# A wider ring of PSUM banks for the second scores, tiled last outputs and a reordered first batch in an attention and expert kernel

**Profiler page.** One profiled execution on the slowest core, in us unless ns is written; L12 is line 12 of the kernel. 1 busy time (PEld: TensorE's weight loads), 2 busy tenths in 40 slices (PEclk: granted clock), 3 DMA queues, 4 the chain that ended last, 5 costly groups with the idle time before them and its releaser, 6 DMA issues.

```text
span 499.8 us, 9450 instructions
## 1 busy us (share of the span) xinstructions
PE 451.6 (90%) x3311; PEld 249.6 (50%) x3311; DVE 349.3 (70%) x757; ACT 286.2 (57%) x547; POOL 255.8 (51%) x430
## 2 busy tenths in 40 slices
PE   7786899999987799999988999999799999999784
PEld 3343444554543344555554566565566465764242
DVE  6678687676588968877977787667675766667351
ACT  1423477666763457666757766558464656555441
POOL 5204364343451278777784336556454737456540
PEclk9898899999997989999999999999899999999669
DMA  8370355532222333444456258256445627243390
GB/s 222 110 146 5 117 160 149 153 102 70 70 73 78 100 94 95 127 121 138 123 154 169 72 157 213 58 143 165 106 106 153 160 67 183 75 86 62 87 258 23
DMA packets 63545, 59.35 MB, mean 119 GB/s; under 512 B 10322, under 2 KB 51974, under 8 KB 63498
## 3 DMA queue, kind: packets, MB, share of 16 engines
q1 hardware_dynamic: 55648, 54.99, 38.6%
q0 software_dynamic: 6656, 3.38, 5.4%
q10 hardware_dynamic: 1194, 0.38, 0.3%
HBM read 34.57 MB, written 26.90 MB: 123 GB/s over the span
## 4 chain that ended last, share of the span: by engine, by line
PE 66%; DVE 13%; ACT 7%; issue 7%; DMA 3%; POOL 2%; SPq 1%; POOLq 0%; DVEq 0%; ACTq 0%
PE bank L1190 14%; PE bank L1171 11%; PE bank L1151 10%; PE bank L1236 6%; PE bank L1228 5%; PE bank L1111 4%; DVE rmax L578 4%; PE bank L1156 4%; ACT probs L1032 3%; PE bank L1133 2%; PE bank L1118 2%; PE bank L1210 2%; PE bank L1358 1%; DVE dsp L449 1%; PE bank L1127 1%
## 5 line engine op out<-in xcount | busy, mean ns | idle before, releaser
L578 DVE TENSOR_REDUCE rmax<-bank 128x1 f32<-128x384 f32 (+3 forms) x352 | 213.5, 635 | 95.0 <-PE bank L1156 93.6
L1032 ACT ACTIVATE probs<-bank 128x512 f32<-128x512 f32 x320 | 185.5, 602 | 140.1 <-PE bank L1171 116.1
L856 POOL TENSOR_SCALAR_AFFINE_SELECT probs<-probs 128x256 f32<-128x256 f32 (+1 forms) x250 | 102.7, 528 | 162.0 <-ACT probs L1032 161.4
L1151 PE MATMUL bank<-K,Q 72*128 72x512 bf16 (+3 forms) x512 | 125.9, 304 | 12.1 <-DVE rmax L578 11.2
L1171 PE MATMUL bank<-Q,K 74*128 74x512 bf16 (+3 forms) x512 | 126.1, 310 | 10.6 <-ACT probs L1032 9.9
L1156 PE MATMUL bank<-maskb,identb 128*128 128x128 bf16 (+2 forms) x352 | 86.9, 247 | 0.0
L1190 PE MATMUL bank<-probs,vaug 128*32 128x512 f32 (+3 forms) x1024 | 82.4, 466 | 1.3 <-POOL probs L856 1.3
L1171 PEld LDWEIGHTS bank<-Q,K 74*128 74x128 bf16 x512 | 45.1, 100 | 74.8 <-ACT probs L1032 33.8
L826 POOL DMA_INDIRECT slot_rows<-xrow,slot x64 | 63.9, 998 | 22.5 <-issue 17.3
L1151 PEld LDWEIGHTS bank<-K,Q 72*128 72x128 bf16 x512 | 43.1, 99 | 42.0 <-DVE rmax L578 20.3
L1190 PEld LDWEIGHTS bank<-probs,vaug 128*32 128x32 f32 x1024 | 31.6, 115 | 52.1 <-issue 42.6
(11 more groups left out here) (142 smaller groups left out, 436.4 us busy)
## 6 DMA issues: line engine op xcount, KB each, us to landing
Q<-q_dram SPq DMA_DIRECT2D x31, 288.0 KB
K<-k_dram SPq DMA_DIRECT2D x93, 96.0 KB
o_dram<-osb SPq DMA_DIRECT2D x28, 256.0 KB, 4.5
q_dram<-parts SPq DMA_DIRECT2D x8, 384.0 KB
k_dram<-parts SPq DMA_DIRECT2D x24, 128.0 KB
ffn_rows<-w2s SPq DMA_DIRECT2D x9, 256.0 KB, 3.6
slot_rows<-w2s SPq DMA_DIRECT2D x8, 264.0 KB, 4.3
dsp<-slot_rows SPq DMA_DIRECT2D x8, 264.0 KB, 3.6
```

The lines of the kernel that those rows point to most:

```text
L578: v.tensor_reduce(rmax[:, j % 2, :].rearrange("p (h t) -> p h t", t=TS)[:, heads[0]:heads[-1] + 1, qt], bank_a[n % 3][:, 0:len(heads) * ke ...
L856: p.affine_select(out=tile, in_=tile, compare_op=ALU.is_ge, fill=0.0, base=0, pattern=[[0, tiles], [1, P]], channel_multiplier=-1).then_in ...
L1032: a.activation(probs[:, j % 2, u * 512:(u + 1) * 512], bank_b[u % 2][:], ACT.Exp, scale=SCALE).then_inc(s["exp_done"], 1)
L1151: t.matmul(bank[:, i * keys:(i + 1) * keys], Q[0:MROW, j, h, qt * P:(qt + 1) * P], K[0:MROW, j, h, 0:keys], start=(i == 0), stop=False, sk ...
```

**Timings so far.**

| what | value |
|---|---|
| median of 3 runs (lowest, highest) | 502.9 us (502.53, 509.58) |
| the profiled execution: time, span | 502.17 us, 499.8 us |
| busy: PE, DVE, ACT, POOL | 451.6, 349.3, 286.2, 255.8 us |
| PE busy in 45 to 60 us, granted clock | 10.34 of 15 us, 0.77 |
| PE busy in 160 to 210 us, granted clock | 44.67 of 50 us, 0.91 |
| PE busy in 210 to 260 us, granted clock | 45.54 of 50 us, 1.00 |
| PE busy in 440 to 470 us, granted clock | 26.41 of 30 us, 0.94 |
| PE busy in 470 to 485 us, granted clock | 13.14 of 15 us, 0.61 |
| PE busy in 485 to 500 us, granted clock | 8.53 of 15 us, 0.94 |
| PE waits for the exponential ahead of second scores, 165 to 285 us | 5.7 us, 12 times |
| last exponential ends | 484.93 us |

**Task.**

```python
xn = layernorm(x)                              # (8, 512, 128)
q, k = rope(heads(xn @ Wq)), rope(heads(xn @ Wk)); v = heads(xn @ Wv)
attn = softmax(where(causal, q @ k.T / 8 ** 0.5, -inf))
a = merge(attn @ v) @ Wo
logits = relu(xn @ rw1 + rb1) @ rw2 + rb2
vals, ids = top_k(logits, 2); p = softmax(vals)
pos = rank of each pick within its expert; keep = pos < 512
disp[ids, pos] += xn * keep
eo = relu(disp @ ew1 + eb1) @ ew2 + eb2
out = x + a + sum over both picks of eo[ids, pos] * p * keep
```

**Change tried.** Four things change together. Between routers and experts (quads 8 to 15) the second scores rotate over four banks, the two of before and banks 6 and 7; from quad 29 on over three. In quads 29 to 31 TensorE adds the mask, as in quads 8 to 14. The last quad's outputs are weighed, copied, turned, scaled, turned back, projected, added and stored in four tiles of 128 queries; the projection of the batch before it and two additions of expert rows come later in the last quad. In the first batch, VectorE's rotary products and moments move between the placing copies, and the second root of GpSimd goes behind six wider copies that replace eighteen.

```diff
-    WARM = 16
+    WARM = (16, 4)
-    MASKED_BY_PE = range(8, 15)
-    FFN_AT = [(2, 0), (2, 2), (2, 4), (2, 8), (3, 0), (3, 1), (3, 7), (3, 8)]
+    UNSHARED = range(8, EXPERT_AT[0] // NU)
+    LAST_EXPERT = 28
+    MASKED_BY_PE = [*range(8, 15), 29, 30, 31]
+    FFN_AT = [(2, 0), (2, 2), (2, 4), (2, 8), (3, 0), (3, 1), (3, 9), (3, 10)]
...
+        def ring(g):
+            if g in UNSHARED:
+                return (3, 4, 6, 7)
+            return (3, 4, 6) if g > LAST_EXPERT else (3, 4)
+        b_banks, b_before, taken_last = [], [], {}
+        for n in range(NU * QUADS * B):
+            i = ring(n // NU)[n % len(ring(n // NU))]
+            b_banks.append(banks[i])
+            b_before.append(taken_last.get(i, -1))
+            taken_last[i] = n
...  (VectorE, first batch)
+            ropes_first(1, 0, bank_proj, bank_misc)
             for m in range(1, len(LED), 2):
...
+                if m == 1:
+                    moments(2)
             for a in range(NA):
                 rowmax(0, 0, a)
+                if a == 3:
+                    normalise(2)
...
             negate(0, 0)
-            for w in range(2):
-                ropes_first(1, w, bank_proj, bank_misc)
-            moments(2)
+            ropes_first(1, 1, bank_proj, bank_misc)
             for a in range(AHEAD):
                 rowmax(0, 1, a)
-                if a == 2:
-                    normalise(2)
             for b in range(B):
                 body(b)
-            scale_o(2)
-            scale_o(3)
-            finish_add(B - 1)
+            for t in range(3):
+                scale_tile(t)
+            add_tile(0)
+            scale_tile(3)
+            for t in range(1, TS):
+                add_tile(t)
...  (TensorE)
             def scores_b(b, j, u):
                 n = NU * (QUADS * b + j) + u
-                at_least(pe, s["exp_done"], n - 1)
+                at_least(pe, s["exp_done"], b_before[n] + 1)
                 if u == 0:
                     pe.wait_ge(m_loaded[j], 16 * (b + 1))
+                    if QUADS * b + j == UNSHARED[0]:
+                        pe.wait_ge(s["counts_copied"], 1)
+                        pe.wait_ge(s["hid_relu"], HJ * B)
+                    if QUADS * b + j == LAST_EXPERT + 1:
+                        pe.wait_ge(s["eo_biased"], E)
...
-            for kt in range(TS):
-                weigh_v(B - 1, 3, kt)
-            turn_o(2)
-            turn_o(3)
-            pe.wait_ge(s["o_scaled"], QUADS)
-            for i in range(TS):
-                ins = t.transpose(bank_proj[:, i * P:(i + 1) * P], otok[:, i * P:(i + 1) * P], ident[:])
-            ins.then_inc(s["ot_ready"], 1)
-            project_o(B - 1)
+            def weigh_tile(i):
+                pe.wait_ge(s["exp_done"], NU * (QUADS * B - 1) + (8, 9, NU, NU)[i])
...
+                for kt in range(i + 1):
+                    for h in range(4):
+                        at, w = PIECE[h, kt]
+                        at += (i - kt) * P
+                        ins = t.matmul((bank_o, bank_misc)[i % 2][VW * h:VW * h + VW, 0:P], vaug[:, QUADS - 1, kt, h, :],
+                                       probs[:, 1, at:at + P], start=(kt == 0), stop=(kt == i), skip_group_check=True)
+                ins.then_inc(s["tile_weighed"], 1)
...
+            weigh_tile(0)
+            weigh_tile(1)
+            turn_tile(0)
+            weigh_tile(2)
+            turn_tile(1)
+            turn_back(0)
+            weigh_tile(3)
+            turn_tile(2)
+            turn_back(1)
+            project_tile(0)
+            turn_tile(3)
+            turn_back(2)
+            project_tile(1)
+            turn_back(3)
+            project_tile(2)
+            project_tile(3)
```

More of the change, by code:

```diff
@@ L204, in build @@
             dT_ready dT_copied eh_ready eh_relu eo_ready eo_biased eo_ready_out eo_added weighing
-            ffn_added out_stored o_turned o_recip o_scaled ot_ready ot_copied""".split():
+            ffn_added out_stored o_turned o_recip o_scaled
+            tile_weighed tile_copied tile_turned tile_recip tile_scaled ot_ready ot_copied tile_projected tile_added""".split():
             s[name] = sem(name)
@@ L410, in _ @@
                 body(b)
-            for b in range(B):
+            for b in range(B - 1):
                 store_out(b)
-            sp.wait_ge(s["out_stored"], 16 * B)
+            for t in range(TS):
+                sp.wait_ge(s["tile_added"], t + 1)
+                i = (B - 1) * TS + t
+                sp.dma_start(ot[:, i, :], rest[:, i, :]).then_inc(s["out_stored"], 16)
+            sp.wait_ge(s["out_stored"], 16 * (B - 1 + TS))
         @block.vector
@@ L604, in finish_add @@
                 dve.wait_ge(s["out_ready"], b + 1)
-                if is_last(b):
-                    dve.wait_ge(s["ffn_added"], B)
                 r = res[:, b * S:(b + 1) * S]
-                v.tensor_tensor(r, bank_o[:], r, ALU.add).then_inc(s["res_added"], 1)
+                v.tensor_tensor(r, (bank_misc if b == B - 2 else bank_o)[:], r, ALU.add).then_inc(s["res_added"], 1)
             def add_ffn(b):
@@ L627, in scale_o, with scale_tile, add_tile @@
                                 turned[:, :, :, 0:DK], rec.broadcast_to([P, TS, 4, DK]), ALU.mult).then_inc(s["o_scaled"], 1)
+            def scale_tile(t):
+                turned = bank_a[t % 2][:, 0:P].rearrange("p (h r) -> p h r", h=4)
+                rec = o_rec[:, 4 * t:4 * t + 4].rearrange("p (h r) -> p h r", h=4)
+                dve.wait_ge(s["tile_turned"], t + 1)
+                if t == 0:
+                    dve.wait_ge(s["o_scaled"], QUADS - 1)
+                v.reciprocal(rec, turned[:, :, DK:DK + 1]).then_inc(s["tile_recip"], 1)
+                dve.wait_ge(s["tile_recip"], t + 1)
+                v.tensor_tensor(otok[:].rearrange("p (t h d) -> p t h d", t=TS, h=HEADS)[:, t, 12:16, :],
+                                turned[:, :, 0:DK], rec.broadcast_to([P, 4, DK]), ALU.mult).then_inc(s["tile_scaled"], 1)
+            def add_tile(t):
+                dve.wait_ge(s["tile_projected"], t + 1)
+                if t == 0:
+                    dve.wait_ge(s["ffn_added"], B)
+                r = res[:, (B - 1) * S + t * P:(B - 1) * S + (t + 1) * P]
+                v.tensor_tensor(r, bank_b[t % 2][:, 0:P], r, ALU.add).then_inc(s["tile_added"], 1)
             def weigh(e):
@@ L729, in body @@
                                 scale_o(j - 2)
+                            if j == 3 and a == 10:
+                                scale_o(2)
                         if b > 0:
@@ L734, in body @@
                                 finish_norm(b - 1)
-                            if (j, a) == (3, PROJECT + 2):
+                            if (j, a) == (3, 8 if last else PROJECT + 2):
                                 finish_add(b - 1)
@@ L880, in _ @@
             root(0)
-            keep_xn(0)
-            root(1)
             pool.wait_ge(s["ident_loaded"], 16)
@@ L888, in _ @@
             for i in range(PARTS):
[L889 to L893, removed]
+                rows = spread[:, 0, i].rearrange("p h (i d k) -> p h i d k", i=PARTS, k=PARTS)[:, :, i]
+                taken = channels.rearrange("p h (d o) -> p h d o", o=1).broadcast_to([P, 4, DK, PARTS])
+                p.tensor_copy(rows, taken).then_inc(s["spread_set"], 1)
+                rows = spread[:, 1, i].rearrange("p h (i d k) -> p h i d k", i=PARTS, k=PARTS)[:, :, :, :, i]
+                taken = channels.rearrange("p h (o d) -> p h o d", o=1).broadcast_to([P, 4, PARTS, DK])
+                p.tensor_copy(rows, taken).then_inc(s["spread_set"], 1)
+            keep_xn(0)
+            root(1)
             keep_xn(1)
@@ L1010, in side @@
                         h = ROUTER_HIDDEN.index(k)
-                        router_relu(r, h, (bank_proj, bank_misc)[h % 2])
+                        router_relu(r, h, (bank_misc, bank_proj)[h % 2])
                     if k == LOGITS:
@@ L1031, in body @@
                             at_least(act, s["pv_done"], g - 1)
-                        a.activation(probs[:, j % 2, u * 512:(u + 1) * 512], bank_b[u % 2][:], ACT.Exp, scale=SCALE).then_inc(s["exp_done"], 1)
+                        a.activation(probs[:, j % 2, u * 512:(u + 1) * 512], b_banks[n][:], ACT.Exp, scale=SCALE).then_inc(s["exp_done"], 1)
                         if u == TURN_MAX + 1 + (n < NU):
@@ L1050, in body @@
                         side(n)
-                        if u == EVICT_O:
+                        if u == (7 if last and j == 3 else EVICT_O):
                             if j > 0:
@@ L1086, in _, with copy_tile, copy_turned @@
                 body(b)
[L1087 to L1091, removed]
+            def copy_tile(t):
+                act.wait_ge(s["tile_weighed"], t + 1)
+                if t == 0:
+                    act.wait_ge(s["o_turned"], 2)
+                a.copy(osb[:, 1, t * P:(t + 1) * P], (bank_o, bank_misc)[t % 2][:, 0:P]).then_inc(s["tile_copied"], 1)
+            def copy_turned(t):
```

(99 more changed lines are left out.)

**Outcome.** Faster: a run takes 4.2% less time than it did.

The changed kernel takes 481.99 us (median of 4 runs, 481.50 to 482.29) against 502.71 us for the kernel before beside it: a ratio of 0.9576 (0.9530 to 0.9621), 21.3 us of 502.7 (20.7 us between the two medians), below the forecast range. The profiled execution took 482.22 us with a span of 480.5 us.

What follows compares the result with a forecast made beforehand. The prediction took TensorE to bound the middle and chains of waits to bound both ends. Its terms -4 -3 +3 -2 -6.7 sum to -12.7 from 502.9, so 490.0 us, range 484 to 497.

Steps and rivals of the forecast that it cites:

- Start: First batch: moving the second normalisation out of its wait for GpSimd's power removes about 5 us, about 1 returns: -4.
- Middle: Between 165 and 285 us, where the ring grows to four banks, lies 5.7 us of TensorE's idle before second scores: -3.
- Masks and late rows in the last quads: Quads 29 to 31: 30 mask matmuls cost TensorE 7.5 us, part absorbed, +3; late gathered rows ordered later, -2.
- the low clock: Last quads: TensorE staying at 0.61 clock makes masks cost about 12 us, start and middle give nothing: about 508; slower 0.03.
- Tail: After the last exponential (484.93): 14.9 us become 8.2; GpSimd's 3.40 us release goes, outputs cut into overlapping quarters: -6.7.

**Why the prediction was right and wrong.**

The direction was right and the time was not: 482.0 us, where 490.0 with a range of 484 to 497 was forecast.

- **Main cause of the outcome.** In two places VectorE had been held up by GpSimd, TensorE then idled 2 to 4 us and its granted clock (a share of its full speed) fell for what followed; the change removes both. With the second normalisation alone put back beside GpSimd's rotary work, the changed kernel took 489.35 us, a ratio to before of 0.9726 where the change has 0.9576: 1.5%, or 7.5 us, though its single runs spread from 484.77 to 491.38 us. With the masks of quad 29 alone (a quad is four heads of one batch, 32 in all) put back on GpSimd it took 483.93 us, a ratio of 0.9648: 3.6 us by the ratios, 1.9 between the medians. Together that is 9 to 11 of the 21 us; the rest lies in the third bank, the tail and pieces that no run took apart.
- **Start, forecast -4: the mechanism failed.** The forecast read the 4.28 us of the second normalisation as a wait for a power on GpSimd. With the normalisation put back as above the power was done some 17 us earlier, yet the two of its four parts that met GpSimd's additions still took 1.19 us each, and the other two 0.34. In the kernel before GpSimd's operations covered 42.96 to 47.67 us, and the normalisation 43.48 to 47.76. The size failed too, since the forecast counted VectorE's time only: TensorE idled 3.88 us behind it and then ran at a granted clock of 0.53 from 46 to 52 us, while the changed kernel has 1.00 there. By quad 3 the first batch had gained 9.1 us in the traces. How much of that reaches the end varies: with its whole order put back the kernel took 487.31 us, 8.6 us more by the ratios and 5.3 between the medians, and 2.6 us more in the one traced execution, where the later wait for the first expert took up the rest.
- **Middle, forecast -3: the step that failed is that the gain would stay.** The four banks did gain 4.0 us between quads 8 and 16. But the first expert waits for 64 scatters of rows on GpSimd, one every 1.3 us, and for its loads. TensorE idled 6.4 us there and came back at a lower clock (0.50 from 265 to 271 us), and 8.6 us of lead were lost in quad 16. Part of that is the spread of single executions: quad 16 took 13.49 us in the trace of the kernel before, but 18.61 us, 3.3 of them idle, in an execution of that kernel with nothing but the masks of quads 29 to 31 changed. With two banks in quads 8 to 15 the kernel takes 480.72 us, a ratio of 0.9566: the ring of four is worth nothing. A wait that showed no idle time in the trace of before was about to be the limit.
- **Masks and late rows in the last quads, forecast +3 and -2: the sign failed.** The 30 matmuls cost their 7.5 us of TensorE's time, as forecast, but what they replace was dearer. In the trace of before, four scatters of expert rows had put GpSimd behind; while it worked off its backlog of masks a negation of 0.17 us took 2.56, TensorE idled 2.06 and the clock fell to 0.52 between 466 and 472 us, so that weighing the values of one quad took 4.50 instead of 2.36. The forecast saw the low clock only as a danger for the change. Quads 29 to 31 became 9.5 us shorter. About 4.4 of that come back when quad 29's masks return to GpSimd, and 2.5 when the third bank is taken away; the remaining 2.6 or so (the later projection among them) were not separated, and the masks alone, put into the kernel before, shortened quads 29 to 31 by 4.8 us in its trace but did not move its time (499.86 us, ratio 0.9997).
- **Tail, forecast -6.7: the new tail was right, the old one was misread.** Forecast from the last exponential to the end were 8.2 us; the trace has 7.8. But the last exponential of the kernel before ended at 488.75 us and not at 484.93, so its tail was 11.0 us and 3.2 were saved, by the traces alone: no run put the old tail back. The chain of waits skips a link there; ScalarE's timeline of the kernel before shows it:

```profile
483.84 1.08 ACT L1032 ACTIVATE probs<-bank 128x512 f32<-128x512 f32 x2 [0.21 <-PE bank L1171]
488.15 0.60 ACT L1032 ACTIVATE probs<-bank 128x512 f32<-128x512 f32 x1 [3.23 <-PE bank L1171]
```

The 3.40 us of "issue" in that chain were TensorE weighing the quad before at a lowered clock (3.58 us), with the last scores behind it, and not GpSimd.

In sum: the two ends brought 9.1 and 12.7 us where 4 and 5.7 were forecast, and the middle took 4.5 back where 3 were to be gained; 2.0 of the traces' 19.3 us lie in quads 6, 7 and 22, which differ as much between traces of kernels that are alike there.

**What to carry to other kernels.**

Where an instruction takes many times its usual time, look at what the other engines run beside it before calling it a wait, and count the clock: where the clock fell, an idle of 2 to 3 us of TensorE here cost another 2 to 6 us in the matmuls after it. Before widening a buffer, find the next thing that the stage behind it waits for and how much slack it has; here the scatters on GpSimd had almost none. Date the end of a stage by the engine's own timeline, not by a chain with a long "issue" in it.

**What the runs showed of the hardware.**

A small VectorE operation was held up for far longer than one GpSimd instruction: the 128x16 negation took 2.56 us while GpSimd ran a row of masks and copies, a mask every 0.4 us, and the 128x128 normalisation took 1.19 us a part beside additions of about 1.15 us. The Trainium skill, SBUF — State Buffer, section Who interferes with whom, says that GpSimd shares a port pair with VectorE's two-port modes, as an exclusive lock held for a whole instruction. The trace agrees for the normalisation, whose parts become as long as GpSimd's additions. The negation goes further than that: its 2.56 us span several GpSimd instructions.

TensorE's granted clock fell to its lower level (0.50, 1.2 GHz) after idles of 2.8 us, and once stayed there for 12 us although TensorE was busy 5.8 to 6.0 of each 6. An idle of that length did not always lower it: TensorE idled 2.6 to 2.7 us in quad 22 in every trace; behind it the clock was 0.80 in 358 to 364 us of the kernel before, and 1.00 in 353 to 359 us of the changed kernel.

The expert's bias load of 64 KB, issued behind three loads of over 250 KB, landed 3.7 to 7.9 us after its issue, by the run. It ends the wait of the first expert, and so may be one reason why single executions of one kernel differ by several us.
